# Sigmoid attention with key blocks by twos on TensorE

**Profile.** The page is one execution under the profiler, slowest core; times in us unless marked ns, Lnnn a source line. Parts: engine busy times, 40 slices in busy tenths (PEclk is TensorE's granted clock), DMA queues, the critical chain, the costliest instruction groups (busy, mean ns, idle before and its releaser), DMA issues.

```text
span 520.6 us, 8040 instructions
## 1 busy us (share of the span) xinstructions
PE 489.6 (94%) x2896; PEld 227.8 (44%) x2896; DVE 268.2 (52%) x527; ACT 243.4 (47%) x423; POOL 166.8 (32%) x179
## 2 busy tenths in 40 slices
PE   7898777999999999899998999999999999999996
PEld 6565545334444444444433443433433444443432
DVE  1988976143233393544755444454444444444442
ACT  2677655544544444343355434444344344444342
POOL 1000111053223345485145145135325415504500
PEclk9899787999999999999999999999999999999999
DMA  7700000000000005841533624542551552464200
GB/s 146 124 0 1 1 0 2 0 1 1 1 1 1 0 2 98 152 94 24 118 66 67 120 67 79 117 87 47 117 111 44 111 119 54 79 118 81 53 0 16
DMA packets 36421, 30.21 MB, mean 58 GB/s; under 512 B 17950, under 2 KB 36382, under 8 KB 36382
## 3 DMA queue, kind: packets, MB, share of 16 engines
q1 hardware_dynamic: 35802, 29.63, 29.0%
q10 hardware_dynamic: 580, 0.07, 0.1%
HBM read 27.79 MB, written 1.90 MB: 57 GB/s over the span
## 4 chain that ended last, share of the span: by engine, by line
PE 82%; DVE 7%; ACT 4%; issue 2%; POOL 2%; DMA 2%; SPq 1%; POOLq 0%; DVEq 0%
PE ps L744 21%; PE ps L756 18%; PE ps L745 13%; PE ps L639 8%; PE ps L650 7%; DVE th L858 3%; PE ps L767 2%; ACT th L345 2%; DMA db<-dt_d 2%; PE ps L682 2%; PE ps L575 2%; PE ps L626 1%; PE ps L547 1%; PE ps L618 1%; PE ps L585 1%
## 5 line engine op out<-in xcount | busy, mean ns | idle before, releaser
L1065 DVE TENSOR_TENSOR prod<-sil,ps 128x371 f32<-128x371 f32 x256 | 138.5, 541 | 152.9 <-ACT sil L457 141.6
L457 ACT ACTIVATE sil<-ps 128x371 f32<-128x371 f32 x256 | 122.8, 480 | 173.7 <-PE ps L745 161.0
L744 PE MATMUL ps<-x,w 64*128 64x371 f32 x512 | 196.7, 500 | 5.8 <-POOL db L301 3.3
L745 PE MATMUL ps<-db,w 64*128 64x371 f32 x512 | 195.0, 500 | 0.0
L301 POOL TENSOR_TENSOR db<-db,x 128x371 f32<-128x371 f32 x128 | 113.6, 925 | 163.9 <-DMA db<-dt_d 163.9
L744 PEld LDWEIGHTS ps<-x,w 64*128 64x128 f32 x512 | 83.9, 184 | 98.1 <-DVE prod L1065 88.7
L756 PE MATMUL ps<-prod,w_s 128*64 128x371 f32 x512 | 108.1, 500 | 0.4 <-DVE prod L1065 0.4
L745 PEld LDWEIGHTS ps<-db,w 64*128 64x128 f32 x512 | 83.9, 184 | 11.8
L409 ACT ACTIVATE att<-ps 108x742 f32<-108x742 f32 (+1 forms) x56 | 43.5, 789 | 59.0 <-PE ps L639 59.0
L756 PEld LDWEIGHTS ps<-prod,w_s 128*64 128x64 f32 x512 | 25.3, 134 | 65.3 <-issue 63.9
L639 PE MATMUL ps<-q_s,k_t 64*108 64x371 f32 (+1 forms) x224 | 48.3, 521 | 1.3 <-DVE q_s L949 1.3
(11 more groups left out here) (120 smaller groups left out, 366.5 us busy)
## 6 DMA issues: line engine op xcount, KB each, us to landing
db<-dt_d SPq DMA_DIRECT2D x30, 742.0 KB, 9.1
xk<-in_x SPq DMA_DIRECT2D x8, 192.0 KB, 4.0
out<-fin SPq DMA_DIRECT2D x8, 162.0 KB
db<-dt_d SPq DMA_DIRECT2D x2, 556.5 KB, 7.6
w<-in_L_ffn_w SPq DMA_DIRECT2D x4, 256.0 KB
w_s<-in_L_ffn_w SPq DMA_DIRECT2D x1, 512.0 KB
db<-dt_d SPq DMA_DIRECT2D x2, 185.5 KB, 3.8
dt_d<-d_t SPq DMA_DIRECT2D x8, 40.5 KB
```

Of the source, the lines that this page charges most:

```text
L457: nc.scalar.activation(sil[e % 2][:], ps[:, e % 2, 0:HALF], ACT.Silu).then_inc(sil_done, 1)
L744: nc.tensor.matmul(ps[:, k, 0:HALF], w12[up, p, k, :], x3[up, c * HALF:(c + 1) * HALF], start=True, stop=True)
L745: nc.tensor.matmul(ps[:, 2 + k, 0:HALF], w12[low, p, k, :], db[c % NDB][low, p, :], start=True, stop=True).then_inc(h_ready, 1)
L1065: tt(prod[e % NPROD][:], sil[e % 2][:], ps[:, 2 + e % 2, 0:HALF], ALU.mult).then_inc(prod_done, 1)
```

**Starting point.**

| what | us |
|---|---|
| median of 3 runs (520.59 to 521.74) | 521.26 |
| profiled execution | 522.3 |
| its span | 520.6 |
| TensorE busy, whole span | 489.6 (94%) |
| TensorE busy, 127 to 187 us (four steps of attention) | 60.00 of 60.00 |
| ScalarE busy there | 28.52 |
| VectorE busy there | 22.20 |
| TensorE busy, 202 to 217 us (end of attention, first experts) | 12.71 of 15.00 |
| sigmoid of one block, ScalarE | 0.79 |

**Task.**

```python
h = tok(x)                         # window attention, 742 tokens are left of each sequence
xn = layernorm(h)
query = xn @ q_weight              # 64 x 64
att = sigmoid(query @ xn.T)        # 742 x 742 of each sequence
h = h + att @ xn
h = h + ffn(layernorm(h))          # 16 experts, the best two of each token, silu(x w1) * (x w2) @ w3
```

**Patch.** On TensorE, scores of key blocks are issued in the pairs (0,1), (2,3), (4,5) and 6, values in the pairs (0,1), (2,3), (4,5); the values of block 6 move behind the first two scores of the next step. `norm_t` now follows those values, `back` follows scores 2 and 3, `query` scores 4 and 5, `gates` score 6, and `key_t` values 0 and 1. There are four `att` tiles in place of two, the two new ones at the end of SBUF, and a sigmoid waits for the values four blocks earlier.

```diff
--- before.py
+++ after.py
@@ -29,6 +29,7 @@
 NPE = E // 2
 NPROD = 4
 NDB = 2
+NATT = 4
 NFIRST = 2
 BIG = 3.0e38
 
@@ -118,7 +119,8 @@
     logit = at("logit", [TW, NB, NT, E])
     r_w = at("r_w", [TW, 2, GB * NT])
     d_t = at("d_t", [NT * E, NB, TW])
-    assert place[0] <= t_end
+    att += [at(f"att{p}", [TW, 2, HALF]) for p in range(2, NATT)]
+    assert place[0] <= 229344
 
     dt_d = nc.dram_tensor("dt_d", [E, TOK], F32).ap()
 
@@ -405,8 +407,8 @@
         def sigmoid(b, j):
             n = (b + j) % 2
             act.wait_ge(s_ps, b * NT + j + 1)
-            since(act, av_done, b * NT + j - 1)
-            nc.scalar.activation(att[n][0:tile_n(j)], ps[0:tile_n(j), 2 * n:2 * n + 2, 0:HALF],
+            since(act, av_done, b * NT + j - NATT + 1)
+            nc.scalar.activation(att[(b * NT + j) % NATT][0:tile_n(j)], ps[0:tile_n(j), 2 * n:2 * n + 2, 0:HALF],
                                  ACT.Sigmoid).then_inc(sig_done, 1)
 
         def x3_out(b, bank=4):
@@ -641,7 +643,7 @@
             last.then_inc(s_ps, 1)
 
         def values(b, j):
-            n = (b + j) % 2
+            n = (b * NT + j) % NATT
             m = tile_n(j)
             pe.wait_ge(sig_done, b * NT + j + 1)
             if j == 0:
@@ -695,31 +697,31 @@
             if b > 0:
                 scores(b, 0)
                 scores(b, 1)
+                values(b - 1, NT - 1)
             if b >= 2:
                 norm_t(b - 2)
-            values(b, 0)
             scores(b, 2)
+            scores(b, 3)
             if b > 0:
                 back(b - 1)
-            values(b, 1)
             if b == NB - 1:
                 pe.wait_ge(x3_sb, NB - 2)
                 dispatch_t(0, 4)
-            scores(b, 3)
+            values(b, 0)
+            values(b, 1)
             if b < NB - 1:
                 key_t(b + 1)
-            values(b, 2)
             scores(b, 4)
-            values(b, 3)
             scores(b, 5)
             if b < NB - 1:
                 query(b + 1)
-            values(b, 4)
+            values(b, 2)
+            values(b, 3)
             scores(b, 6)
             if b >= 2:
                 gates(b - 2)
+            values(b, 4)
             values(b, 5)
-            values(b, 6)
 
         key_t(0, first=0)
         bands_t(NPAIR - 1)
@@ -733,6 +735,7 @@
         pe.wait_ge(h_sb, NB)
         for b in range(NB):
             step(b)
+        values(NB - 1, NT - 1)
 
         def expert(c, e):
             k, p = e % 2, e // 2
```

**Effect.** Run time went down by 1.1%.

The changed kernel takes 515.42 us (median, 512.78 to 517.48) against 521.26 us before: ratio 0.9886, 95% interval 0.9854 to 0.9918, some 5.8 us (4.3 to 7.6 us by the interval).

A forecast was written before the change was run, and what follows sets the result against it. The prediction took the order of TensorE's instructions to set the length of an attention step: 5.3 us from fewer boundaries, 0.5 us taken back, so 521.3 - 4.8 = 516.5 us, range 515.0 to 518.6 us.

The forecast's parts named there:

- The price of a boundary: Attention steps on TensorE: each change of matmul form costs about 0.165 us; a full step has 11 in place of 15.
- Few new waits: Attention steps: few new waits on TensorE; tightest at the query behind the key transposes, some 0.5 us to spare.
- Eight steps of equal worth, less 0.5 us for the last: Attention: four boundaries of 0.165 us in eight steps make 5.3 us; 0.5 us taken back for the last step.
- The late value block and the dispatch: Last step's end: dispatch transpose waits for VectorE, late through the last value block, and experts wait behind; 0.5 us lost.
- The gain is handed on: Expert stage: bound by TensorE, it hands the 4.8 us gain on to the end, giving 516.5 us.
- The way to the other side: Experts' start: late last value block delays routing and dispatch; some 6 us of waiting, 522.5 us; slower given 0.04.

The follow-up runs named there:

- the run with the small matmuls apart: The changed kernel with only the `back` transposes moved between values 0 and 1 and the gates between values 4 and 5: 519.31 us.

**Why the prediction was right.**

The main cause of the 5.8 us is that TensorE changes less often between forms of matmul (scores, gates and `back` with 64 rows; values with two column halves; full-width transposes; the 64 x 64 query). One change costs about 0.16 us that the profile counts as busy time; a full step of attention has 11 in place of 15 and fell from 14.69 us to 14.01 us. What in a change of form takes the time was not separated. Put back by moving only `back` and the gates between value matmuls, with every other part of the change kept, the changes brought the step to 14.63 us and the kernel from 515.4 us to 519.3 us, 3.9 us of the 5.8 us. A smaller part, 0.93 us, are waits on sigmoids in steps 0 and 1 that the new order took away.

- **The price of a boundary.** A boundary is one change of form. Its price was read off rows of the old order, where lone pairs and doubled pairs stood side by side: 0.165 us, 0.66 us for four in a step. Measured: 0.67 us a step over steps 2 to 6. Right.
- **Few new waits.** Right in the full steps, where none came, not even at the query behind the key transposes, which was named as the tightest place; but only because of the four sigmoid tiles: with two the new order waits in each step and the kernel takes 518.2 us. Four tiles in the old order gave nothing (521.8 us against 520.9 us for the kernel before, timed beside it).
- **Eight steps of equal worth, less 0.5 us for the last.** Two sizes were off, against each other. The list of waits had been read from 120 us on, so steps 0 and 1 were not seen: there the last value block and the first of the next step had waited 0.93 us on sigmoids in the old order. With these gone, nine boundaries fewer and one value block (some 0.6 us) moved on into step 2, the stretch up to step 2 gained 3.12 us, where two full steps of boundaries had been counted at 1.3 us. And step 7 gave -0.18 us up to the dispatch, where the boundaries less the 0.5 us taken back had it at +0.16 us. The forecast gain of 4.8 us was 1.0 us short of the measured one, and that it was not further off is in part luck, since the two errors had opposite signs.
- **The late value block and the dispatch.** The prediction took back 0.5 us because the dispatch transposes would wait for VectorE, held up by the late last value block, and the experts on them. The wait came (0.74 us), and the experts do hang on the dispatch; but the reason is another. The chain of work of the changed kernel on the way into the experts, and below it the same place before:

```profile
182.94 0.55 DVE q_s L952
...
183.52 0.26 DVE logit L978
...
188.69 0.64 DVE logit L1023
...
189.47 0.57 PE ps L691 x4
...
195.23 8.88 DMA db<-dt_d
```

```profile
189.02 1.24 PE ps L682 x14
...
190.28 0.26 DVE logit L975
```

  Before, VectorE took up the logits as soon as TensorE ended the gates; after, it comes to them from the copy of the query, 1.0 us behind the gates (they end at 182.5 us), and TensorE waits 0.74 us for the dispatch weights. What holds VectorE is its own list of work, which starts behind the `back` of step 6: it is busy for 13.39 us of the 13.90 us from 175.4 us on. From that `back` to the dispatch transposes (174.17 to 189.47 us) it takes 15.30 us. With the last value block put back into its own step it takes 15.29 us, and TensorE still waits, 0.87 us. Before, TensorE itself needed 16.42 us for this way and waited for nothing at its end. From the dispatch transposes the way to the second expert pair is as long as before, 15.70 us against 15.56 us. By this chain what TensorE saves behind the dispatch in step 7 counts for nothing, and all hangs on how early the dispatch comes: 7.54 us earlier, 7.40 us at the second expert pair.
- **The gain is handed on.** Right but for 0.5 us that the expert stage lost by the end in the profiled run; its waits on VectorE's products are 3.0 us against 2.5 us. Why was not tried.
- **The way to the other side**, experts that start several us late, did not come about: TensorE's waits at the experts' start are 3.4 us in all, against 3.3 us.

The late last value block took away one wait of 0.27 us in step 1 and none in the full steps. Put back into its own step it saves another boundary (13.86 us a step), and the kernel took 516.3 us in four runs, not told apart from 515.4 us.

**What to carry to other kernels.**

Where TensorE is busy all the time, read the distances between the starts of its rows, and not only its idle time: a row of one form cost less in this kernel when its neighbour had the same form, and the count of changes of form times that difference is the gain to be had by reordering. Give the engines between such doubled rows enough buffers, or the reordering turns part of its gain into waits. Look also for the work inside the reordered stretch on which the next stage waits: only what is saved ahead of it comes through.

**What the runs showed of the hardware.**

The stretch just ahead of the attention has the same instructions in all kernels, and its length moved with TensorE's granted clock. From the last group of `band_a` transposes to the first attention matmul it took 12.05 us before (81.56 to 93.61 us), 11.31 us after (81.07 to 92.38 us) and 9.67 us in the run with the small matmuls apart (81.73 to 91.40 us); in the run with the last value block back in its own step, with a clock of 1.00 too, it was again 9.67 us. The windows from 80 to 92 us, before and after (length, busy time and count of TensorE, its weight loads, VectorE, ScalarE, GpSimd; granted clock; DMA share, GB/s):

```profile
80.00:92.00 12.00, 9.27 (x52) 5.88 (x51) 7.57 (x14) 6.89 (x10) 2.58 (x1) 0.72 0.01 2
```

```profile
80.00:92.00 12.00, 8.85 (x54) 6.16 (x54) 7.05 (x12) 7.03 (x10) 2.58 (x1) 0.86 0.01 2
```

The mean clock was 0.72 before, 0.86 after and 1.00 in the run with the small matmuls apart; below 1.00, part of the stretch ran at 1.2 in place of 2.4 GHz. In all three TensorE waited twice on VectorE in these windows, 1.4 us and then 1.3 to 1.5 us. In the run with the small matmuls apart the first expert matmuls took 0.82 us in place of 0.47 us, after a wait of 0.81 us; in the changed kernel a wait of 1.53 us at the same place was followed by matmuls of 0.47 us. What decides it these runs don't show. It is a reason to compare distances inside a stretch rather than spans: the lengths of the full steps of one profile agree to 0.02 us, while the times of the changed kernel spread over 4.7 us.
